# A gated cross-attention and feed-forward layer: output weights split one row earlier, and one left-side split moved in front of a right-side split

**Profiler page.** How to read it: one execution, slowest core, us unless ns; L and a number is a source line. 1 busy time by engine, 2 the same in 40 slices (tenths; PEclk the granted TensorE clock), 3 DMA queues, 4 the chain that set the end, 5 groups by cost and what they waited for, 6 DMA issues and landing times. The chain is left out here.

```text
span 1506.1 us, 19337 instructions
## 1 busy us (share of the span) xinstructions
PE 1478.5 (98%) x6944; PEld 1230.8 (82%) x6944; DVE 1057.9 (70%) x1615; ACT 684.2 (45%) x1086; POOL 324.7 (22%) x380
## 2 busy tenths in 40 slices
PE   9998999999899999999999999999999999999999
PEld 9977878777788888888888888887887788888887
DVE  5556556656688677886778867777776876687664
ACT  5676546546644343443434434335543643363221
POOL 1433323232322422114221132200032024200000
PEclk9999999999999999999999999999999999999999
DMA  9787766576562544337563365414255635485443
GB/s 365 260 284 265 249 203 236 190 248 212 187 210 65 189 170 152 95 81 186 168 156 87 88 182 156 118 56 196 84 188 189 222 124 196 141 296 173 164 165 112
DMA packets 170221, 267.74 MB, mean 178 GB/s; under 512 B 24976, under 2 KB 93712, under 8 KB 167824
## 3 DMA queue, kind: packets, MB, share of 16 engines
q1 hardware_dynamic: 124272, 170.03, 36.8%
q0 software_dynamic: 24064, 79.71, 14.5%
q10 hardware_dynamic: 21792, 16.78, 3.4%
HBM read 169.97 MB, written 96.50 MB: 177 GB/s over the span
## 5 line engine op out<-in xcount | busy, mean ns | idle before, releaser
L993 PE MATMUL ps_o<-v_hi,pt_hi 128*128 128x512 f32 x512 | 205.5, 401 | 1.7 <-ACT m_stage L1238 1.2
L993 PE MATMUL ps_s<-m_hi,x_hi 128*128 128x512 f32 x512 | 201.0, 393 | 0.0
L995 PE MATMUL ps_o<-v_hi,pt_lo 128*128 128x512 f32 x512 | 200.1, 391 | 0.0
L995 PE MATMUL ps_s<-m_hi,x_lo 128*128 128x512 f32 x512 | 199.5, 390 | 0.0
L994 PE MATMUL ps_o<-v_lo,pt_hi 128*128 128x512 f32 x512 | 199.4, 390 | 0.0
L994 PE MATMUL ps_s<-m_lo,x_hi 128*128 128x512 f32 x512 | 199.2, 389 | 0.0
L1315 ACT ACTIVATE pt_hi<-ps_t 128x512 fp32r<-128x512 f32 x64 | 38.1, 595 | 233.8 <-PE ps_t L1094 233.8
L1728 DVE TENSOR_TENSOR l_lo<-l_raw,l_hi 128x512 fp32r<-128x512 f32 x168 | 126.3, 797 | 0.0
L1664 DVE TENSOR_TENSOR probs<-ps_s,sbias 128x512 f32<-128x512 f32 x64 | 44.1, 689 | 112.4 <-PE ps_s L995 67.3
L993 PE MATMUL ps_o<-r_hi,l_hi 128*128 128x512 f32 x288 | 112.8, 392 | 4.8 <-DVE l_lo L1728 1.7
L1697 DVE SCALAR_TENSOR_TENSOR acc<-ps_o,tanh_g,acc 128x512 f32<-128x512 f32 x128 | 93.0, 746 | 34.2 <-PE ps_o L995 34.2
(11 more groups left out here) (211 smaller groups left out, 3137.7 us busy)
## 6 DMA issues: line engine op xcount, KB each, us to landing
v_scratch<-v_stage POOLq DMA_DIRECT2D x96, 256.0 KB, 4.2
m_scratch<-m_stage POOLq DMA_DIRECT2D x96, 192.0 KB, 5.0
r_raw<-r_scratch SPq DMA_DIRECT2D x18, 1024.0 KB, 8.5
wo_raw<-wo SPq DMA_DIRECT2D x64, 256.0 KB, 3.2
m_raw<-m_scratch SPq DMA_DIRECT2D x64, 256.0 KB
v_raw<-v_scratch SPq DMA_DIRECT2D x16, 1024.0 KB
l_raw<-w SPq DMA_DIRECT2D x64, 256.0 KB, 3.8
wq_ring<-wq_t SPq DMA_DIRECT2D x48, 256.0 KB, 5.2
```

The lines of the kernel that those rows point to most:

```text
L993: pe.matmul(ps, w_hi_ap, m_hi_ap, start=first, stop=False, skip_group_check=resumed)
L995: return pe.matmul(ps, w_lo_ap, m_hi_ap, start=False, stop=final, skip_group_check=resumed)
```

**Old kernel.**

| what | before |
|---|---|
| median of 3 runs | 1509.05 us (1508.06 to 1509.84) |
| the profiled execution, its time | 1507.86 us |
| its span | 1506.1 us |
| TensorE busy | 1478.5 us (98%) |
| VectorE busy | 1057.9 us (70%) |
| ScalarE busy | 684.2 us (45%) |
| granted TensorE clock, 380 to 400 us | 1.00 |
| granted TensorE clock, 400 to 420 us | 0.91 |
| TensorE busy in 400 to 420 us | 15.60 us |
| load of one unit of Wo, issue to landing | 3.2 us (median) |

**Task.**

```python
def attention(query, kv, Wq, bq, Wkv, bkv, Wo, bo):      # 32 heads of 128, 8 key/value groups, 64 keys
    q = (query @ Wq + bq).reshape(B, L, NKV, G, HDIM)
    k_, v_ = jnp.split(kv @ Wkv + bkv, 2, axis=-1)
    k = k_.reshape(B, Lk, NKV, HDIM)
    v = v_.reshape(B, Lk, NKV, HDIM)
    scores = jnp.einsum('blkgd,bmkd->bkglm', q, k) * scale
    attn = jax.nn.softmax(scores, axis=-1)
    o = jnp.einsum('bkglm,bmkd->blkgd', attn, v).reshape(B, L, NHEAD * HDIM)
    return o @ Wo + bo

def ffn(x, w12, b12, w3, b3):
    x12 = jnp.einsum('bsk,mk->bsm', x, w12) + b12
    x1, x2 = jnp.split(x12, 2, axis=-1)
    return jnp.einsum('bsm,nm->bsn', jax.nn.silu(x1) * x2, w3) + b3

# x (4, 512, 1024), ctx (4, 64, 1024), all float32
x = x + jnp.tanh(g_xattn[0]) * attention(layernorm(x), ctx, ...)
x = x + jnp.tanh(g_ffn[0]) * ffn(layernorm(x), ...)
```

**Modification.** Two things move; no instruction is added or left out. In the woven rows the splits of Wo's units go to other places in the order of ScalarE and VectorE: those of part (n+1, 0) to the end of row n, in front of the split of v, those of part (n, 1) to the start of row n, where it has two units, or, where it has four (rows 10 and 11), two by two into the middle of the row, one pair behind `probs_hi`/`probs_lo` and one behind the exponentials (on VectorE between the two `accumulate`). On VectorE the last piece of m_lo also goes behind `accumulate`, for i + 1 < SG, which are rows 3, 7 and 11. In block 0 of the feed-forward layer the first left side of block 1 is split in front of the block's "late" right side (number 6), and on VectorE `mix_left` goes there too.

```diff
--- before.py
+++ after.py
@@ -257,6 +257,23 @@
         if turn[0] == "V" and turn[5] == 0:
             out.append(((turn[1] * KC + turn[2]) * 2 + turn[3]) * 2 + turn[4])
     return out
+
+
+def row_units(n, part):
+
+    return wo_units(WOVEN.get((n, part), ()))
+
+
+def ahead_units(n):
+
+    units = row_units(n, 1)
+    return units if len(units) <= WO_RING // 2 else []
+
+
+def late_units(n, half):
+
+    units = row_units(n, 1)
+    return units[2 * half:2 * half + 2] if len(units) > WO_RING // 2 else []


 ACT_TURN, DVE_TURN = {}, {}
@@ -1373,36 +1390,38 @@
                             split_wo_hi(unit)
                 else:
                     products_out([turn])
+            for unit in row_units(0, 0):
+                split_wo_hi(unit)
             for n in range(NS + 2):
                 i, t = divmod(n, T)
                 soon = token_step(n + 1)
                 if soon and soon[2] == 0:
                     root(ln1(soon[1]) if soon[0] == "L1" else ln2(soon[1]))
-                for unit in wo_units(WOVEN.get((n, 0), ())):
+                for unit in ahead_units(n):
                     split_wo_hi(unit)
                 products_out(WOVEN.get((n, 0), ()))

                 ahead = t == T - 1 and i + 1 < NI
-                units = wo_units(WOVEN.get((n, 1), ()))
-                long_row = len(units) > WO_RING // 2
-                for unit in units if not long_row else ():
-                    split_wo_hi(unit)
                 if ahead:
                     split_m_hi(i + 1, 0)
                     split_m_hi(i + 1, 1)
                 if 1 <= n <= NS:
                     probs_hi(n - 1)
+                for unit in late_units(n, 0):
+                    split_wo_hi(unit)
                 if ahead:
                     split_m_hi(i + 1, 2)
                 if n < NS:
                     exponentials(n)
+                for unit in late_units(n, 1):
+                    split_wo_hi(unit)
                 if ahead:
                     split_m_hi(i + 1, 3)
-                for unit in units if long_row else ():
-                    split_wo_hi(unit)
                 if token_step(n):
                     tokens_hi(*token_step(n))
                 products_out(WOVEN.get((n, 1), ()))
+                for unit in row_units(n + 1, 0):
+                    split_wo_hi(unit)
                 if t == 1 and i < NI:
                     for half in range(2):
                         for piece in range(2):
@@ -1483,9 +1502,10 @@
                     split_left_hi(blk + 1, 0)
                     split_left_hi(blk + 1, 1)
                 copy_product(blk, 2)
+                if more and blk == 0:
+                    split_left_hi(blk + 1, 0)
                 split_right_hi_at(blk, "late")
                 if more and blk == 0:
-                    split_left_hi(blk + 1, 0)
                     split_left_hi(blk + 1, 1)
                 split_right_hi_at(blk, "mixed")
                 if more:
@@ -1773,6 +1793,8 @@
                             split_wo_lo(unit)
                 else:
                     products_out([turn])
+            for unit in row_units(0, 0):
+                split_wo_lo(unit)
             for n in range(NS + 2):
                 b, at_step = divmod(n, SG * T)
                 i, t = divmod(n, T)
@@ -1783,25 +1805,23 @@
                 soon = token_step(n + 1)
                 if soon and soon[2] == 0:
                     inverse_roots(ln1(soon[1]) if soon[0] == "L1" else ln2(soon[1]))
-                for unit in wo_units(WOVEN.get((n, 0), ())):
+                for unit in ahead_units(n):
                     split_wo_lo(unit)
                 if n < NS:
                     softmax_start(n)
                 products_out(WOVEN.get((n, 0), ()))
-                units = wo_units(WOVEN.get((n, 1), ()))
-                long_row = len(units) > WO_RING // 2
-                for unit in units if not long_row else ():
-                    split_wo_lo(unit)
                 if ahead and i + 1 < SG:
                     split_m_lo(i + 1, 0)
                     split_m_lo(i + 1, 1)
                 if 1 <= n <= NS:
                     probs_lo(n - 1)
+                for unit in late_units(n, 0):
+                    split_wo_lo(unit)
                 if ahead:
                     split_m_lo(i + 1, 2)
                 if n < NS:
                     softmax_end(n)
-                if ahead:
+                if ahead and i + 1 >= SG:
                     split_m_lo(i + 1, 3)
                 if token_step(n) and token_step(n)[0] == "L1":
                     tokens_lo(*token_step(n)[1:])
@@ -1809,10 +1829,15 @@
                     split_right_lo(3)
                 if n >= 2:
                     accumulate(n - 2, 0)
+                for unit in late_units(n, 1):
+                    split_wo_lo(unit)
+                if n >= 2:
                     accumulate(n - 2, 1)
-                for unit in units if long_row else ():
+                if ahead and i + 1 < SG:
+                    split_m_lo(i + 1, 3)
+                products_out(WOVEN.get((n, 1), ()))
+                for unit in row_units(n + 1, 0):
                     split_wo_lo(unit)
-                products_out(WOVEN.get((n, 1), ()))
                 if t == 1 and i < NI:
                     for half in range(2):
                         for piece in range(2):
@@ -1909,10 +1934,11 @@
                 if not hidden:
                     output(blk, 0)
                 split_right_lo_at(blk, "first")
-                split_right_lo_at(blk, "late")
                 if more:
                     mix_left(blk + 1)
                     split_left_lo(blk + 1, 0)
+                split_right_lo_at(blk, "late")
+                if more:
                     split_left_lo(blk + 1, 1)
                 split_right_lo_at(blk, "mixed")
                 if blk == 1:
```

**Estimate beforehand.** TensorE, busy for 98% of the span, was taken to set the time, so little but its idle time could be won. Terms of 7.0, 2.2, 3.6 and 0.6 us sum to 13.4: 1509.05 - 13.4 = 1495.7 us, range 1493.0 to 1499.5.

**After the run.** New time over old: 0.9927, so faster.

| | before | changed |
|---|---|---|
| median | 1508.78 us (1508.06 to 1509.84, 4 runs) | 1498.03 us (1495.85 to 1499.51, 4 runs) |
| ratio | | 0.9927, 95% interval 0.9910 to 0.9944 |
| the profiled execution, its time | 1507.86 us | 1496.63 us |
| its span | 1506.1 us | 1494.7 us |
| TensorE busy | 1478.5 us (98%) | 1477.5 us (99%) |

A forecast was written before the change was run, and what follows sets the result against it.

The forecast's parts named there:

- The waits for Wo's splits in rows 0 to 9 and on acc in rows 3 and 7 go: TensorE, rows 0 to 9: 2.7 us on wo_lo, 1.25 us on "issue" and 2.2 us on acc were to go.
- Row 10 gains 3.0 us: TensorE in row 10: a wait of 1.5 us on "issue" in each part was to go.
- Row 11 gains 3.6 us: Row 11: of 6.2 us, wait of 4.40 us plus 1.8 of clock, 2.6 us of waits remain, 3.6 come back.
- Block 0 gains 0.6 us: Block 0: the 1.7 us on l_lo go, but product 6 reaches the last block_sum 1.1 us too soon; 0.6 remain.
- The gain is carried to the end: From 480 us on TensorE has next to no idle time, so all 13.4 us were to reach the end.
- The strongest case against the forecast: ScalarE stands at an unlanded Wo unit, reading out no banks; 20 us over ten rows, time 1516 us; slower, chance 0.02.

**Why the prediction was right on the whole, and too large by 2 us.**

The main cause of the gain is that TensorE waits less, in the twelve rows with woven value products, for a split of Wo that stood too late in the order, or for a bank that VectorE had yet to read. Its starts show 11.59 us gained between the scores of row 0 and those of row 12, out of a span that shrank by 11.4 us; its busy time changed by 1.0 us. Moving only the splits of Wo gained 7.04 us of that and took the time to 0.9945 of before (0.9930 to 0.9959). Moving only the last piece of m_lo behind the two `accumulate` gained 3.49 us and took it to 0.9974 (0.9963 to 0.9986). The prediction was 1495.7 us with a range of 1493.0 to 1499.5, from a sum of 13.4 us; measured was 1498.03 us, and the terms below tell where the sum was too large.

- **The waits for Wo's splits in rows 0 to 9 and on acc in rows 3 and 7 go: right.** The prediction's terms for them are 2.7 us on wo_lo, 1.25 us on "issue" (0.70 in row 2, 0.55 in row 6) and 2.2 us on acc, 6.15 us in all; the rows measured 6.57 us. In rows 3 and 7 the wait on acc went from 1.60 to 0.46 us each, and in the kernel where only the m_lo piece was moved it did the same, while with the splits of Wo alone it stayed at 1.60 us. So the piece, and not the splits of Wo that left these rows too, freed the bank: VectorE waits 1.18 us for m_hi there when the splits are gone.
- **Row 10 gains 3.0 us: too large by 1.3 us.** The prediction summed a wait of 1.5 us on "issue" in each part of the row (which has eight value products in either part, as row 11 has, and four key products besides) and looked for no wait behind them. This is the term that was most wrong. In (10, 0) the wait had covered a second one. ScalarE may write v_raw only when v_lo has been made from it, and the four splits of Wo now stand in front of v_lo on VectorE. ScalarE waited 1.94 us for v_lo, and TensorE 1.00 and 0.22 us for the banks; the row gained 1.74 us, and all of it in (10, 1): with the splits of the second parts of rows 10 and 11 put back behind the softmax (one run), row 10 took 32.84 us against 32.83 before. With two of the four units in front of v and two behind it (one run), the wait of 1.00 us went and the row was 1.00 us shorter. So the order of v and Wo, and not ScalarE's speed, cost that 1.00 us.
- **Row 11 gains 3.6 us: nearly right in size, 3.28 us, and its parts were well named.** The prediction put 2.6 us of waits on the two `accumulate` and a late read-out; the trace shows 1.22 and 0.94 us and a gap of some 0.3 us. It also counted 1.8 us of lost clock as won back. In the kernel before, the 24 value matmuls behind the wait take 7.19 us (404.61 to 411.80), seven of them 0.43 us apart and one 0.40; at 0.23 us they would take 5.45, so the 1.8 us was a good estimate. What the prediction didn't see is that this part is not safe. With the splits of Wo alone, with the m_lo piece alone, and with the splits of (10, 1) and (11, 1) back behind the softmax, the waits of row 11 were 3.31, 3.26 and 3.29 us and the clock fell each time. With the moves of Wo's splits and of the m_lo piece together they were 2.16 us, and the clock stayed at 1.00 in two kernels, but fell in a third with the same waits (0.73 on average over 4 us), which cost that kernel's row 1.10 us.
- **Block 0 gains 0.6 us: right there, but not in the time.** The 1.73 us on l_lo became 1.12 us on the last block_sum, as predicted, because VectorE does the same work up to that sum in either order: the sum ended 644.02 us behind the start of row 12 before and 643.61 us behind it after. Product 6 started 0.76 us earlier. Of this nothing shows in the time: the move alone ran at 0.9999 of before (0.9990 to 1.0009), and the change without it at 0.9925 (0.9908 to 0.9941) beside the full change's 0.9927. The interval of the move alone still has room for 0.75 us either way.
- **The gain is carried to the end: right but for 0.71 us.** Behind product 6 the changed kernel took 446.72 us against 446.01. The largest item is a wait in front of product 6 of block 15 that was 0.15 us and is 1.28 us, where ScalarE waited 0.83 us for the load of a right side; a wait on c_sb in block 7 shrank from 1.16 to 0.69 us. In the eight kernels that were traced, the four with block 0's move have 0.44 to 1.34 us of the wait in block 15 and the four without it at most 0.15. The load was started 278.0 to 278.7 us behind product 6 of block 0 in all of them, but took 7.63 to 8.54 us with the move and 7.05 to 7.34 without. Whether the move brings that or it is chance is open.

The whole sum: 13.4 us were predicted, and the span of the profiled execution shrank by 11.4. Against the prediction, rows 0 to 9 gave 0.4 us more, row 10 gave 1.3 less, row 11 gave 0.3 less, block 0 gave 0.15 more, the part behind it 0.7 less, and 0.3 were lost in front of row 0, where nothing was moved. The median shrank by 10.8 us. The four runs of the changed kernel lie 3.7 us apart, and a fall of the clock in row 11, worth 1.1 us between two kernels with the same waits, explains only a part of that. The mean granted clock of a whole run is 0.999 in each profiled execution in which the clock fell in row 11 and 1.000 in both in which it stayed. By that mark it fell in one of the four runs of the changed kernel (1499.51 us) and in three of the four with block 0 put back, while a run of 1499.43 us kept its clock; what spreads the times is open.

The strongest case against the forecast, ScalarE stopped at a unit of Wo that hasn't landed, did not come about, though its mechanism is there: up to row 12 ScalarE waited 6.9 us, in five waits of at most 1.9, for loads of Wo, against one wait of 1.4 us before. The oldest of the five, 1.43 us in front of row 0, is that one; behind each of the others ScalarE still had to wait 0.3 us or more for TensorE to finish the product that it reads out next. So they cost nothing, and each row from 0 to 11 is shorter than before or within 0.01 us of it.

**What to carry to other kernels.**

Before summing the waits that a reordering removes, follow each to the next thing that the same instruction or its successors need: here a wait of 1.56 us in row 10 gave way to two of 1.22 us in all, and the row gained nothing by it; one of 1.73 us in block 0 gave way to one of 1.12. When one engine's queue feeds several consumers, order it by who is due first, also inside a batch: four splits put in front of v were 1.0 us worse than two in front and two behind. And compare kernels by distances between fixed points of the bottleneck engine, since single terms of 0.5 to 3 us drown in a spread of 3 us between runs; here the same row took 31.08 to 31.12 us in three kernels.

**What the runs showed of the hardware.**

TensorE's granted clock fell from 1.00 to half speed behind waits shorter than the 4.40 us of the kernel before: matmuls of 512 columns start 0.43 us apart instead of 0.23 behind a wait of 3.26 us, one of 3.29 us, and a pair of 2.38 and 0.93 us. The 24 matmuls behind the wait of 4.40 us took 7.19 us in the kernel before and 6.90 us with block 0's move alone, where the slow ones came first, against 5.45 us at full clock. The two distances are the two levels, 1.2 and 2.4 GHz, and no third lasted (single matmuls at a change lie between them); the 0.65 or 0.73 of a stretch of 4 us is a mixture. The Trainium skill ("TensorE: Matmul & The Clock Gate", section "What's actually happening") says that the activity monitor sets only these two levels, and the eight traces agree.

Less expected: a pair of waits of 1.22 and 0.93 or 0.94 us left the clock alone in two traces and brought it down in a third, whose row 11 took 26.66 us instead of 25.56. The same section says that the monitor behind the gate runs free and doesn't start with the kernel; if that is so, the same waits may or may not cost clock, depending on when they come. These three traces agree with it without proving it.
